# Embedded waits, cast placement, q eviction timing and k/v weight order in a two-layer attention and mixing kernel

### What does this kernel compute?

```python
def attn_a(x):                                  # 32 heads of 128, one shared k and v head
    qkv = x @ Wqkv                              # 4096 -> 32*128 + 128 + 128
    scores = einsum('bhqd,bkd->bhqk', q, k) * d ** -0.5 + alibi
    probs = softmax(where(causal, scores, NEG_INF))
    return (probs @ v).reshape(B, S, H) @ Wo

def ffn(x):                                     # 4 streams of 1024 columns
    x_norm = x * rsqrt(mean(x * x) + RMS_EPS)
    H_res = sinkhorn_log(x_norm @ W_res.T + base, iters=50, tau=0.1)   # 4 x 4 per token
    H_pre, H_post = softmax(...), softmax(...)
    H_res = (1 - g) * I + g * H_res
    y = einsum('btnc,btn->btc', x_streams, H_pre) @ W_branch
    return einsum('btij,btjc->btic', H_res, x_streams) + y * H_post

x = x + attn_a(layernorm(x))
x = x + ffn(layernorm(x))
x = x + (layernorm(x) @ weight.T + bias)        # attn_b, 4096 x 4096
x = x + ffn(layernorm(x))
```

### What was edited?

Five edits. In the Sinkhorn loop the waits of VectorE for its own last result move from separate wait instructions into the instructions that need them, and the plan counts 1.7 us instead of 1.9 us for an iteration. All 65 weight pieces are issued in attention, and the loop that issued the last 11 in the first pass is gone. The q matmuls of the next head end, and its q is evicted, one job earlier. The load of the k/v weights waits until tile 0 has landed. Nothing that is computed changes.

```diff
--- before.py
+++ after.py
@@ -81,7 +81,7 @@
 
     fill = [[] for _ in range(NJ)]
     for h in range(1, NH):
-        a, z = JFIRST[h - 1], JLAST[h - 1] - 1
+        a, z = JFIRST[h - 1], JLAST[h - 1] - 2
         cnt = z - a + 1
         for f in range(NF):
             fill[a + (f * cnt) // NF].append((h, f))
@@ -101,7 +101,7 @@
 for _q in range(RING, NQUARTER):
     LOAD_AT[QUARTER_JOB.get(_q - RING, 0)].append(_q)
 
-PIECES = 54
+PIECES = 65
 PIECE_JOB = [4 + (NJ - 12) * _k // PIECES for _k in range(PIECES)]
 
 
@@ -151,7 +151,7 @@
     for q in range(4):
         evs = sorted(mm_due(q + 1, cb, t) for cb in range(8) for t in range(4)) if q < 3 else []
         steps = [("stats", 3.0), ("logits", 10.0)]
-        steps += [(("sink", it), 1.9) for it in range(SINK_ITERS - 1)] + [("coef", 3.0)]
+        steps += [(("sink", it), 1.7) for it in range(SINK_ITERS - 1)] + [("coef", 3.0)]
         for u in range(4):
             steps += [(("streams", u), 4.9)]
             steps += [(("mix", u, r3), 4.9) for r3 in range(3)] + [(("branch", u), 4.9)]
@@ -517,6 +517,8 @@
         g.memset(eps1[:], LN_EPS)
         g.memset(epsr[:], RMS_EPS)
         g.memset(vt[:, :, 128], 1.0).then_inc(s_con, 1)
+
+        g.wait_ge(d_x[0], 16)
         g.dma_start(wkv_bf[:].rearrange("p c n -> p (c n)"), wkv[:]).then_inc(d_wkv, 16)
 
         def load_quarter(k):
@@ -557,9 +559,6 @@
                 else:
                     cast_piece(done if done < 32 else done - 1)
                 done += 1
-        for m in range(PIECES - 1, 64):
-            g.wait_ge(s_mm, 4 * (1 + 6 * (m - PIECES + 1) // (65 - PIECES)))
-            cast_piece(m)
 
         def load_in(t16):
             q, u = t16 // 4, t16 % 4
@@ -935,7 +934,7 @@
                 act.wait_ge(s_pv, n - 2)
             act.activation(probsT[:, n % 3, 0:w], probs[:, n % 2, 0:w], AF.Exp,
                            scale=SLOPES[h]).then_inc(s_ex, 1)
-            if n == JLAST[h] - 1 and h + 1 < NH:
+            if n == JLAST[h] - 2 and h + 1 < NH:
                 evict_q(h + 1)
 
         def pair_copy(st, cb, t):
@@ -1292,29 +1291,27 @@
 
             for it in range(SINK_ITERS - 1):
                 yield PLAN[(q, ("sink", it))]
+
                 if it == 0:
                     v.reduce_sum(Sm[:], Kp[:], AX.X).then_inc(s_dv, 1)
                     n_dv[0] += 1
                 else:
-                    v.tensor_tensor(Tb[:], Kp[:], rows(vb[:]), ALU.mult).then_inc(s_dv, 1)
+                    v.tensor_tensor(Tb[:], Kp[:], rows(vb[:]), ALU.mult)._wait_ge(
+                        s_dv, n_dv[0]).then_inc(s_dv, 1)
                     n_dv[0] += 1
-                    v.wait_ge(s_dv, n_dv[0])
-                    v.reduce_sum(Sm[:], Tb[:], AX.X).then_inc(s_dv, 1)
+                    v.reduce_sum(Sm[:], Tb[:], AX.X)._wait_ge(
+                        s_dv, n_dv[0]).then_inc(s_dv, 1)
                     n_dv[0] += 1
-                v.wait_ge(s_dv, n_dv[0])
-                v.reciprocal(ub[:], Sm[:]).then_inc(s_dv, 1)
+                v.reciprocal(ub[:], Sm[:])._wait_ge(s_dv, n_dv[0]).then_inc(s_dv, 1)
                 n_dv[0] += 1
-                v.wait_ge(s_dv, n_dv[0])
                 v.tensor_tensor(Tb[:], Kp[:].rearrange("p a i j -> p a j i"), rows(ub[:]),
-                                ALU.mult).then_inc(s_dv, 1)
+                                ALU.mult)._wait_ge(s_dv, n_dv[0]).then_inc(s_dv, 1)
                 n_dv[0] += 1
-                v.wait_ge(s_dv, n_dv[0])
-                v.reduce_sum(Sm[:], Tb[:], AX.X).then_inc(s_dv, 1)
+                v.reduce_sum(Sm[:], Tb[:], AX.X)._wait_ge(s_dv, n_dv[0]).then_inc(s_dv, 1)
                 n_dv[0] += 1
-                v.wait_ge(s_dv, n_dv[0])
-                v.reciprocal(vb[:], Sm[:]).then_inc(s_dv, 1)
+                v.reciprocal(vb[:], Sm[:])._wait_ge(s_dv, n_dv[0]).then_inc(s_dv, 1)
                 n_dv[0] += 1
-                v.wait_ge(s_dv, n_dv[0])
+            v.wait_ge(s_dv, n_dv[0])
             yield PLAN[(q, "coef")]
             v.tensor_tensor(Tb[:], Kp[:], rows(vb[:]), ALU.mult).then_inc(s_dv, 1)
             n_dv[0] += 1
```

### What does the profiler show before the change?

The page is one execution under the profiler, slowest core; times in us unless marked ns, Lnnn a source line. Parts: engine busy times, 40 slices in busy tenths (PEclk is TensorE's granted clock), DMA queues, the critical chain, the costliest instruction groups (busy, mean ns, idle before and its releaser), DMA issues.

```text
span 2650.5 us, 51659 instructions; the slowest of 8 cores (2620.5 to 2650.5 us)
## 1 busy us (share of the span) xinstructions
PE 2172.2 (82%) x18802; PEld 1334.2 (50%) x18802; DVE 1685.1 (64%) x3157; ACT 1196.2 (45%) x1587; POOL 121.8 (5%) x240
## 2 busy tenths in 40 slices
PE   4788999999999899998778798898989988995011
PEld 4778666666666666675434344444434443442000
DVE  5878456677777677774100047885688747783687
ACT  4889444556565566565321222454135522442021
POOL 0000111111000010000000000000000000000000
PEclk9999999999999999999889899999999999997566
DMA  8987765655667866435998885686658865684013
GB/s 236 297 278 284 109 101 96 101 96 106 97 100 93 112 99 103 77 72 173 160 207 208 235 262 187 195 284 236 211 171 262 263 238 174 209 269 159 0 63 127
DMA packets 87270, 447.21 MB, mean 169 GB/s; under 512 B 10640, under 2 KB 10800, under 8 KB 59952
## 3 DMA queue, kind: packets, MB, share of 16 engines
q0 software_dynamic: 26656, 173.33, 33.7%
q1 hardware_dynamic: 60368, 270.59, 31.7%
HBM read 482.98 MB, written 136.32 MB: 234 GB/s over the span
## 4 chain that ended last, share of the span: by engine, by line
PE 55%; DVE 19%; issue 10%; DMA 8%; ACT 6%; DVEq 1%; ACTq 0%; SPq 0%; POOL 0%; POOLq 0%
PE psm L753 20%; PE psq L652 15%; PE pss L678 7%; PE pv L692 7%; DMA wsl<-wo_bf_d 5%; DVE bn L1121 3%; DVE probs L1172 2%; DVE Tb L1308 2%; DVE ub L1305 2%; DVE vb L1315 2%; DMA xt<-xq 2%; PE psy L815 2%; DVE Sm L1312 2%; DVE Sm L1302 2%; DVE Tb L1299 1%
## 5 line engine op out<-in xcount | busy, mean ns | idle before, releaser
L753 PE MATMUL psm<-wsl,actT 128*128 128x512 bf16 x4096 | 943.7, 386 | 65.7 <-DMA wsl<-wo_bf_d 55.9
L1172 DVE TENSOR_TENSOR probs<-pss,mask 128x1024 f32<-128x1024 f32 (+6 forms) x630 | 587.7, 954 | 244.0 <-PE pss L678 205.7
L936 ACT ACTIVATE probsT<-probs 128x1024 bf16<-128x1024 f32 (+1 forms) x480 | 501.2, 1044 | 412.2 <-DVE probs L1172 403.2
L753 PEld LDWEIGHTS psm<-wsl,actT 128*128 128x128 bf16 x4096 | 394.4, 99 | 532.1 <-issue 109.5
L652 PE MATMUL psq<-lnT_own,wq_bf 128*128 128x512 bf16 x2048 | 520.4, 382 | 4.9 <-issue 4.9
L678 PE MATMUL pss<-q_bf,kfm 128*128 128x128 bf16 x3783 | 292.2, 220 | 52.4 <-ACT q_bf L915 48.0
L1185 DVE TENSOR_TENSOR xs<-psm,xs 128x512 f32<-128x512 f32 x128 | 87.1, 689 | 360.5 <-PE psm L753 184.5
L692 PEld LDWEIGHTS pv<-vt,probsT 128*128 128x128 bf16 x3783 | 254.6, 98 | 116.0 <-issue 16.0
L692 PE MATMUL pv<-vt,probsT 128*128 128x129 bf16 x3783 | 296.8, 222 | 9.7 <-ACT probsT L936 5.9
L952 ACT ACTIVATE xb<-xs,nm 128x512 bf16<-128x512 f32 x128 | 91.9, 718 | 466.9 <-DVE xs L1185 466.5
L678 PEld LDWEIGHTS pss<-q_bf,kfm 128*128 128x128 bf16 x3783 | 233.5, 98 | 58.4 <-issue 57.4
(11 more groups left out here) (138 smaller groups left out, 1652.6 us busy)
## 6 DMA issues: line engine op xcount, KB each, us to landing
wsl<-wo_bf_d SPq DMA_DIRECT2D x64, 1024.0 KB, 7.5
wsl<-wbt_bf_d SPq DMA_DIRECT2D x64, 1024.0 KB, 6.7
xt<-xk SPq DMA_DIRECT2D x24, 2048.0 KB, 8.9
wq_bf<-wq POOLq DMA_DIRECT2D x128, 256.0 KB, 5.8
wo_bf_d<-wo POOLq DMA_DIRECT2D x32, 1024.0 KB, 10.8
wbt_bf_d<-wbt POOLq DMA_DIRECT2D x32, 1024.0 KB, 12.1
x_d<-xs SPq DMA_DIRECT2D x128, 256.0 KB, 7.6
xbuf<-x_d POOLq DMA_DIRECT2D x16, 2048.0 KB, 12.0
```

Of the source, the lines that this page charges most:

```text
L753: ins = pe.matmul(psm[t][:], actT[st % 2][:, f, 128 * t:128 * (t + 1)], wsl[k % 4][:, ff, :], start=(f == 0), stop=(f == NF - 1 and st < 2))
L936: act.activation(probsT[:, n % 3, 0:w], probs[:, n % 2, 0:w], AF.Exp, scale=SLOPES[h]).then_inc(s_ex, 1)
L1172: ins = v.tensor_tensor(probs[:, n % 2, 128 * pos:128 * (pos + cnt)], pss[n % 2][:, 128 * pos:128 * (pos + cnt)], mask[:, 128 * b:128 * (b ...
```

### How fast was the old version?

| what | value |
|---|---|
| median of 3 runs | 2651.98 us (2648.36 to 2785.86) |
| profiled execution | 2653.34 us, span 2650.5 us |
| spans of the 8 cores | 2620.5 to 2650.5 us |
| mean granted TensorE clock, slowest core | 0.934 |
| TensorE matmul busy | 2172.2 us (82%) |
| VectorE busy | 1685.1 us (64%) |
| ScalarE busy | 1196.2 us (45%) |

### Did it help?

Run time went down by 4.8%.

The changed kernel takes 2518.01 us (median of 4 runs, 2514.75 to 2520.93), the kernel before beside it 2650.17 us (2640.85 to 2785.86): ratio 0.9519, 95% interval 0.9498 to 0.9539. That is 132 us less; 116 were forecast, and the time lies in the range. In some executions, 2785.86 us among them, the cores of one die show a lower granted clock and the time is longer; ratios, stage times and the times of the experiments leave these out, and without them the kernel before takes 2648.36 us. The terms of the sum fared less well than their total.

The account below looks back on a forecast made before the run. The prediction took the kernel's stages to have different limits, touched in five places. Its terms, 58 + 33 - 3 + 12 + 17 + 1 = 118 us, take 2652 to about 2535 us; predicted 2536 us, range 2498 to 2580.

Parts of the forecast that it names:

- The casts leave the first pass: First Wo pass: moving the last eleven weight casts away ends TensorE's waits for slices; 58 us less.
- The same casts run in attention instead: Attention: the moved casts load DMA engines that are 0.63 busy, and nothing waits for them; 3 us taken back.
- the strongest way to the other side: Casts make attention DMA-bound, q weights late, embedded waits save nothing: about 2620 us, within 2%; "same" was given 0.05.
- ScalarE copies the next head's q out of TensorE's output memory one job earlier: Attention: earlier eviction cuts TensorE's 48.0 us of q waits, though it may wait for VectorE's mask add; 33 us less.
- The last Sinkhorn: Last quarter, VectorE's chain alone: embedded waits save 0.04 us per step, 0.24 x 49 = 12 us less.
- The three passes with a Sinkhorn under their matmuls: Three quarters under matmuls: 12 us less of VectorE each, about half showing since TensorE has the rest; 17 us less.
- The later k/v load: Start: tile 0 lands earlier and the k/v weights later, with the same bytes in all; 1 us less.

### Why was the prediction right in total, and where its terms were off?

The measured time fell by 132 us, from 2650 to 2518 us, and the forecast was 2536 us. Three causes share it, and each was shown by putting it back alone. On the mean span of the 8 cores, which fell by 127.3 us, it cost 38.0 us to let eleven casts of weights to bf16 run beside the first Wo pass again, 42.2 us to let TensorE wait for the next head's q again, and 48.8 us to give the Sinkhorn loop its separate wait instructions and its old plan figure again. That is 129.0 us together, so the three leave next to nothing to each other's interplay or to anything else. All three were named beforehand; their sizes were wrong in both directions and the errors mostly cancelled. That the total came within 18 us is therefore in part luck.

1. The casts leave the first pass: forecast 58 us, too much. The mechanism was right: with the casts put back into the pass, it took 290.7 us instead of 247.0 on the mean of the cores, and DMA was 0.95 busy instead of 0.69. The size was taken from the slowest core of the kernel before, whose pass took 312.2 us and was the odd one; the others took 287.2 to 294.8 us. The pass gained 45.9 us on the mean. The Trainium skill's page "DMA: Bandwidth & Descriptors", section on queues, rings and completion order, says that each DMA engine goes round its queues packet by packet; by that a slice on one queue shares every engine with a cast on another, whatever the order of issue. The trace fits this: TensorE stood 55.9 us for slices of Wo on the slowest core and 27.3 to 34.7 us on the others, and 0 us without the casts; that the sharing goes packet by packet no run here shows.

2. The same casts run in attention instead: forecast 3 us lost, a little low. With them all there and the new q timing attention takes 904.6 to 911.1 us, with eleven fewer 901.0 us: some 7 us, with a spread of about as much. Attention had DMA to spare (0.63 busy before and 0.80 after on the slowest core) and did not become DMA-bound, so the strongest way to the other side did not happen.

3. ScalarE copies the next head's q out of TensorE's output memory one job earlier, so that TensorE no longer waits for it: forecast 33 us, too little. With the q timing put back alone attention grew by 44 us, and TensorE's waits for q came back from 7.2 to 51.0 us. I had feared that two jobs without q matmuls would turn the saved wait into a wait for VectorE; those waits are 6.0 us in all. What counts is where the copy stands in ScalarE's order: with it alone put back, the q matmuls still ending early, the kernel took 2591.6 us, slower than with both put back (2553.6 us).

4. The last Sinkhorn, which has no matmuls beside it: forecast 12 us, measured 21.5. A step's gap fell from 0.09 to between 0.02 and 0.03 us, where I had expected to keep half of it. All of the gap but this rest was the price of a wait that is an instruction of its own. The Trainium skill's page "Perfetto Trace Analysis", section on per-engine timelines, draws this: an instruction that the sequencer handles alone holds it until its semaphore has come, while a VectorE instruction waits in a queue of its own, already decoded. By that what the sequencer adds to each step should go, and the trace agrees (2.05 us became 1.64 us for six steps).

5. The three passes with a Sinkhorn under their matmuls: forecast 17 us, measured 23.8. This is where the reading failed most, behind a figure that looks close. The step took 12 us of VectorE's time as saved in each pass and let about half of it show, since TensorE has the rest to do. In truth VectorE saves 20 us in each, 60 in all, and 52.5 of them show if the work is merged in the old order; the change's own new plan figure of 1.7 us per iteration costs 29.0 us of these. With only that figure put back to 1.9 us the kernel took 2479.1 us. I had treated the plan figure as if it did nothing; it sets the order in which four streams of instructions are merged on TensorE, ScalarE and VectorE for the rest of the pass, also behind the Sinkhorn. In the new order TensorE makes a group of transposes later than ScalarE needs them, and ScalarE waits 52 to 55 us for them in the run instead of 17 us; that this wait makes the whole 29.0 us is not shown.

6. The later k/v load: forecast 1 us gained, can't be told from nothing. With it put back the kernel took 2513.4 us, and the first scores start between 278.0 and 281.9 us in all kernels.

The strongest rivals fall by the same runs. That the passes with a Sinkhorn gained from emptier DMA queues is excluded, since with only the Sinkhorn loop and its plan put back they took 879.1 us again, against 879.4 before, and with only the casts put back they kept their gain (856.4 us). That the first pass gained from the new q timing is excluded, since with only the q timing put back it took 246.8 us.

### What carries over to other kernels?

Price a stage on all cores before taking a gain from it: the slowest core of a run may owe its place to just that stage. A chain of short dependent instructions pays for every wait that is an instruction of its own (0.07 us each here, 0.41 us in each of 49 iterations, so 20 us per Sinkhorn), so embed the waits first. And where the order of the engines' work comes from planned times, a changed planned time is a change of its own and wants its own run: here the figure nearer to the measured iteration gave the slower kernel.

### What did the runs show of the hardware?

A wait of TensorE can cost more than its length. With the q copy late and the q matmuls early, TensorE waited 24.7 us for q in 270 us of the early heads, in ten waits of up to 2.8 us; the granted clock of the stretch was 0.96, with 5 us windows of 0.54 to 0.85 at or right behind five of the waits, and matmuls of 512 columns took up to 634 ns. With both late, 13.1 us of waits of up to 2.2 us on the same core left the clock at 1.00 and the matmuls at 379 ns. In the first pass the same shows on a larger scale: clock 0.85 in the stretch in which TensorE kept running out of slices, 1.00 once they came in time. The levels are 2.4 and 1.2 GHz; a mean of 0.85 is 30% of the stretch at the lower one.

The casts took more of the DMA engines' time than their bytes suggest. In the first pass the engines were 0.94 busy at 214 GB/s with the casts beside the slices, and 0.69 busy at 212 GB/s without them.
